# A two-layer graph attention kernel: both projections from half-precision pairs, the end of layer norm on ScalarE, one low-part pass per block of values, and the last batch's second projection pulled ahead

### What is the reference?

```python
def gat_layer(x, mask, W, a_src, a_dst, bias, concat):
    xl = (x @ W).reshape(B, N, H, F)
    asrc = jnp.einsum('bnhf,hf->bnh', xl, a_src)
    adst = jnp.einsum('bnhf,hf->bnh', xl, a_dst)
    e = jax.nn.leaky_relu(asrc[:, :, None, :] + adst[:, None, :, :], 0.2)
    e = jnp.where(mask[..., None], e, -1e9)
    attn = jax.nn.softmax(e, axis=1)
    out = jnp.einsum('bsdh,bshf->bdhf', attn, xl)
    out = out.reshape(B, N, H * F) if concat else out.mean(axis=2)
    return out + bias

mask = (adj > 0) | jnp.eye(N, dtype=bool)[None]
h = jax.nn.elu(gat_layer(x, mask, W1, att_src1, att_dst1, b1, concat=True))   # 256 -> 4 heads x 128
h = gat_layer(h, mask, W2, att_src2, att_dst2, b2, concat=False)              # 512 -> 1 head x 256
out = _layernorm(x + h)                       # (x - mean) / sqrt(var + 1e-5)
```

### What does the change do?

- Both projections work on half-precision pairs. `x`, `W1`, the hidden layer and `W2` are scaled by powers of two and split into a high and a low part; each product becomes three half-precision products. Layer 2 thereby goes from 4 products of 32 bits to 12 of half precision per block (the profile's L469 has two records for each of the 4). The hidden layer needs two passes more per group of four blocks: `high_part_h` on ACT and `low_part_h` on DVE, behind the ELU.
- The low part of layer 1's values is one DVE subtraction per block in place of four; for it ACT writes the scaled values back in place, and makes the high part in one copy more.
- The layer norm's last pass goes from DVE to ACT (`y * rstd + shift`); GpSimd makes three small operations per block in place of one. On DVE residual and statistics now precede the low part.
- In the last batch the second projection is made in two groups of four blocks, in slots 32 and 34, with two banks by turns; the chain of factors of its layer 2 then runs in slots 36 to 39.
- The setup splits `W2`, and takes extremes of `W1`, `W2` and `b1`; ACT takes a sum of squares of each block of `x`. These go into the judgement.

```diff
-        w1 = sb("w1", [P, 2, KC, HF + NA], F32R)
+        w1 = sb("w1", [P, KC, HF + NA])
...
+        hTs = hT[:].rearrange("p h n -> p (h n)").bitcast(F16).rearrange("p (h k n) -> p h k n", h=H, k=2)
+        w2s = w2[:].rearrange("p c v -> p (c v)").bitcast(F16).rearrange("p (c k v) -> p c k v", c=FC, k=2)
...
+            def ends(i):
+
+                return isinstance(i, int) and i == B - 1
+
+            def proj2_blocks(i, L):
+
+                if not ends(i):
+                    return range(L - S1, L - S1 + 1)
+                return {S1: range(0, GB), S1 + 2: range(GB, T)}.get(L, range(0))
+
...
                     for dst, cols in ((dst_a[:, 0:WA], slice(0, WA)), (dst_b[:, 0:HF // 2], slice(WA, HF + NA))):
-                        steps = [(x_part, w_part, c) for x_part, w_part in ((0, 1), (0, 0), (1, 0)) for c in range(KC)]
-                        for k, (x_part, w_part, c) in enumerate(steps):
-                            last = nc.tensor.matmul(dst, xT[:, n % 2, x_part, c, :],
-                                                    w1[:, w_part, c, cols],
-                                                    start=(k == 0), stop=(k == len(steps) - 1))
+                        for c in range(KC):
+                            if not split:
+                                last = nc.tensor.matmul(dst, xT[:, n % 2, c, :], w1[:, c, cols], start=(c == 0), stop=(c == KC - 1))
+                                continue
+                            for k, (x_part, w_part) in enumerate(((0, 1), (0, 0), (1, 0))):
+                                last = nc.tensor.matmul(dst, xTs[:, n % 2, x_part, c, :], w1s[:, c, w_part, cols],
+                                                        start=(c == 0 and k == 0), stop=(c == KC - 1 and k == 2))
...
                     for c in range(FC):
-                        last = nc.tensor.matmul(proj_ps[:, 0:V2W], hT[:, c, n * P:(n + 1) * P], w2[:, c, :],
-                                                start=(c == 0), stop=(c == FC - 1))
+                        if not split:
+                            last = nc.tensor.matmul(proj2_bank(i, n)[:, 0:V2W], hT[:, c, block], w2[:, c, :],
+                                                    start=(c == 0), stop=(c == FC - 1))
+                            continue
+                        for k, (h_part, w_part) in enumerate(((0, 1), (0, 0), (1, 0))):
+                            last = nc.tensor.matmul(proj2_bank(i, n)[:, 0:V2W], hTs[:, c, h_part, block], w2s[:, c, w_part, :],
+                                                    start=(c == 0 and k == 0), stop=(c == FC - 1 and k == 2))
...
+                def high_part_h(i, g):
+                    q, part = g * GB // T, g % (T // GB)
+                    act.wait_ge(h_ready, i * GROUPS + g + 1)
+                    if g == 0 and not first(i, 1):
+                        act.wait_ge(proj2_done, i * T)
+                    nc.scalar.mul(hTs[:, q, 0, part * GB * P:(part + 1) * GB * P], z[:], HSCALE).then_inc(h_high, 1)
...
-                    nc.scalar.copy(xT[:, n % 2, 0, :, :].rearrange("p c n -> p (c n)"), xtr_ps[:, 0:KC * P]).then_inc(xT_high, 1)
+                    whole = xtr_ps[:, 0:KC * P]
+                    if split:
+                        if b * T + n >= 2:
+                            act.wait_ge(x_norms_ready, b * T + n - 1)
+                        nc.scalar.mul(xTs[:, n % 2, 0, :, :].rearrange("p c n -> p (c n)"), whole, XSCALE).then_inc(xT_high, 1)
...
+                def take_x_norms(b, n):
+
+                    q = b * T + n
+                    act.wait_ge(xT_high, q + 1)
+                    if q >= 1:
+                        act.wait_ge(x_norms_ready, q)
+                    nc.scalar.activation(x_squares[:], xTs[:, n % 2, 0, :, :].rearrange("p c n -> p (c n)"), ACT.Square,
+                                         scale=1.0 / XSCALE, accum_out=x_norms[:, q:q + 1]).then_inc(x_norms_ready, 1)
...
-                        last = nc.scalar.activation(dst[:, q, :], raw1[:, n, q * F:(q + 1) * F], ACT.Copy, scale=E1[:, n, q:q + 1])
-                    last.then_inc(v1_hi, 1)
+                        last = nc.scalar.activation(dst[:, q, :], of_head[:, q, :], ACT.Copy, scale=E1[:, n, q:q + 1])
+                    if not split:
+                        last.then_inc(v1_hi, 1)
+                        return
+                    last.then_inc(v1_scaled, 1)
+                    act.wait_ge(v1_scaled, b * T + n + 1)
+                    nc.scalar.copy(v1s[:, n, :, 0, 0:F], of_head).then_inc(v1_hi, 1)
...
+                def layer_norm(i, d):
+                    act.wait_ge(shift_ready, (i - 1) * T + d + 5)
+                    nc.scalar.activation(y[:, d % XR, :], y[:, d % XR, :], ACT.Identity, bias=rstd[:, d % 4, 0:1],
+                                         scale=rstd[:, d % 4, 1:2]).then_inc(y_ready, 1)
...
 +                        if l2 and 0 <= L - S1 - 3 < T:
+                            layer_norm(i, L - S1 - 3)
...
+                        if ends(i) and L > S1:
+                            for n in proj2_blocks(i, L - 1):
+                                copy_raw2(i, n)
...
                 def inverse_deviation(b, d):
-                    pool.wait_ge(var_ready, b * T + d + 1)
+                    q = b * T + d + 1
+                    hold(pool, mv_ready, q)
+                    hold(pool, y_ready, q)
+                    nc.gpsimd.tensor_scalar(rstd[:, d % 4, 0:1], mv[:, d % 4, 1:2], EPS, None, ALU.add).then_inc(var_ready, 1)
+                    hold(pool, var_ready, q)
                     nc.gpsimd.tensor_tensor(rstd[:, d % 4, 1:2], rstd[:, d % 4, 0:1], halfpow[:], ALU.pow).then_inc(rstd_ready, 1)
+                    hold(pool, rstd_ready, q)
+                    nc.gpsimd.tensor_scalar(rstd[:, d % 4, 0:1], mv[:, d % 4, 0:1], rstd[:, d % 4, 1:2], -1.0,
+                                            ALU.mult, ALU.mult).then_inc(shift_ready, 1)
...
                     dve.wait_ge(e_ready, i * GROUPS + g + 1)
+                    if split:
+                        nc.vector.scalar_tensor_tensor(out=z[:], in0=e[:], scalar=-1.0, in1=z[:],
+                                                       op0=ALU.add, op1=ALU.max).then_inc(h_ready, 1)
+                        return
...
+                def low_part_h(i, g):
+                    q, part = g * GB // T, g % (T // GB)
+                    cols = slice(part * GB * P, (part + 1) * GB * P)
+                    dve.wait_ge(h_high, i * GROUPS + g + 1)
+                    nc.vector.scalar_tensor_tensor(out=hTs[:, q, 1, cols], in0=z[:], scalar=HSCALE, in1=hTs[:, q, 0, cols],
+                                                   op0=ALU.mult, op1=ALU.subtract).then_inc(hT_ready, 1)
...
+                def aggregate_moments(i, d):
+
+                    q = (i - 1) * T + d + 1
                     hold(dve, stats_ready, q)
+                    hold(dve, shift_ready, q)
                     nc.vector.bn_aggr(mv[:, d % 4, :], stats[:, d % 4, :]).then_inc(mv_ready, 1)
-                    dve.wait_ge(mv_ready, q)
-                    nc.vector.tensor_scalar(rstd[:, d % 4, 0:1], mv[:, d % 4, 1:2], EPS, None, ALU.add).then_inc(var_ready, 1)
-
-                def layer_norm(i, d):
-                    dve.wait_ge(rstd_ready, (i - 1) * T + d + 1)
-                    nc.vector.tensor_scalar(y[:, d % XR, :], y[:, d % XR, :], mv[:, d % 4, 0:1], rstd[:, d % 4, 1:2],
-                                            ALU.subtract, ALU.mult).then_inc(y_ready, 1)
...
-                    high, low = (xT[:, n % 2, k, :, :].rearrange("p c n -> p (c n)") for k in range(2))
-                    nc.vector.tensor_tensor(low, xtr_ps[:, 0:KC * P], high, ALU.subtract).then_inc(xT_ready, 1)
+                    high, low = (xTs[:, n % 2, k, :, :].rearrange("p c n -> p (c n)") for k in range(2))
+                    nc.vector.scalar_tensor_tensor(out=low, in0=xtr_ps[:, 0:KC * P], scalar=XSCALE, in1=high,
+                                                   op0=ALU.mult, op1=ALU.subtract).then_inc(xT_ready, 1)
...
-                    for q in range(H):
-                        last = nc.vector.scalar_tensor_tensor(out=v1s[:, n, q, 1, 0:F], in0=raw1[:, n, q * F:(q + 1) * F],
-                                                              scalar=E1[:, n, q:q + 1], in1=v1s[:, n, q, 0, 0:F],
-                                                              op0=ALU.mult, op1=ALU.subtract)
-                    last.then_inc(v1_lo, 1)
+                    nc.vector.tensor_tensor(v1s[:, n, :, 1, 0:F], raw1[:, n, :].rearrange("p (h f) -> p h f", h=H),
+                                            v1s[:, n, :, 0, 0:F], ALU.subtract).then_inc(v1_lo, 1)
...
+                            row_max2(B)
+                        if ends(i) and L == L_CHAIN2_LAST + 1:
+                            factors2(B, 1 - par, 4)
                         for n in range(T):
                             if nxt and L == mask_slot(i, n):
...
```

(58 more changed lines are left out.)

232 lines of the change are left out of this document (161 added, 71 removed).

### What did one profiled run look like?

How to read it: one execution, slowest core, us unless ns; L and a number is a source line. 1 busy time by engine, 2 the same in 40 slices (tenths; PEclk the granted TensorE clock), 3 DMA queues, 4 the chain that set the end, 5 groups by cost and what they waited for, 6 DMA issues and landing times.

```text
span 919.4 us, 24270 instructions
## 1 busy us (share of the span) xinstructions
PE 806.8 (88%) x9409; PEld 749.0 (81%) x9409; DVE 759.0 (83%) x1759; ACT 477.8 (52%) x1553; POOL 199.5 (22%) x199
## 2 busy tenths in 40 slices
PE   2558988999989998999989998999989999899682
PEld 1457977998889987999889987998879988888561
DVE  3498849898988989899898989899888989994573
ACT  1835765766437652775537653675537653643300
POOL 0001200220403123130412223130412214102122
PEclk9869999999999999999999999999999999999987
DMA  6433232512145123522145032522145131302112
GB/s 191 139 109 131 71 94 93 165 57 105 52 163 167 26 98 112 171 82 105 47 148 183 18 111 85 196 84 105 41 134 173 36 111 59 99 2 76 49 47 64
DMA packets 46731, 91.87 MB, mean 100 GB/s; under 512 B 5712, under 2 KB 32016, under 8 KB 45584
## 3 DMA queue, kind: packets, MB, share of 16 engines
q1 hardware_dynamic: 46608, 90.23, 29.8%
HBM read 73.27 MB, written 8.55 MB: 89 GB/s over the span
## 4 chain that ended last, share of the span: by engine, by line
DVE 41%; PE 40%; ACT 7%; issue 5%; DMA 3%; POOL 1%; SPq 0%; DVEq 0%; POOLq 0%; ACTq 0%
DVE p L778 17%; PE acc L504 9%; PE acc L505 9%; PE acc L506 9%; DVE v L917 5%; PE proj_ps L469 5%; PE proj_ps L446 3%; DVE v L927 3%; PE misc_ps L446 2%; PE htr_ps L455 2%; DVE y L827 2%; ACT v L648 2%; DVE stats L819 2%; DVE y L812 2%; DVE p L786 2%
## 5 line engine op out<-in xcount | busy, mean ns | idle before, releaser
L504 PE MATMUL acc<-v,p 128*128 128x129 f16 (+1 forms) x2560 | 511.2, 234 | 19.9 <-DVE p L778 12.9
L506 PE MATMUL acc<-v,p 128*128 128x129 f16 (+1 forms) x2560 | 510.5, 233 | 0.0
L505 PE MATMUL acc<-v,p 128*128 128x129 f16 (+1 forms) x2560 | 510.4, 232 | 0.0
L778 DVE SCALAR_TENSOR_TENSOR p<-G,ug,mask 128x1024 f32<-128x1024 f32 x256 | 326.8, 1280 | 5.7 <-DMA G<-g_rows 5.6
L504 PEld LDWEIGHTS acc<-v,p 128*128 128x128 f16 x2560 | 254.7, 99 | 29.1 <-issue 20.4
L505 PEld LDWEIGHTS acc<-v,p 128*128 128x128 f16 x2560 | 253.7, 99 | 15.6
L506 PEld LDWEIGHTS acc<-v,p 128*128 128x128 f16 x2560 | 252.1, 98 | 7.5
L595 ACT ACTIVATE z<-acc,rden 128x128 f32<-128x128 f32 x256 | 93.8, 368 | 134.1 <-DVE rden L791 132.6
L730 POOL TENSOR_SCALAR_AFFINE_SELECT mask<-mask 128x128 int8<-128x128 int8 x64 | 72.2, 1129 | 356.0 <-DVE mask L771 355.9
L724 POOL TENSOR_TENSOR rstd<-rstd,halfpow 128x1 f32<-128x1 f32 x64 | 65.5, 1024 | 300.8 <-DVE rstd L823 300.8
L469 PE MATMUL proj_ps<-w,hT 128*128 128x258 f32 x512 | 122.8, 382 | 7.3 <-ACT raw L666 6.0
(11 more groups left out here) (97 smaller groups left out, 875.0 us busy)
## 6 DMA issues: line engine op xcount, KB each, us to landing
adj<-in_adj_dram SPq DMA_DIRECT2D x64, 512.0 KB, 4.3
G<-g_rows SPq DMA_DIRECT2D x40, 512.0 KB, 4.3
x_t<-in_x_dram SPq DMA_DIRECT2D x64, 128.0 KB, 4.7
mask<-mask SPq DMA_DIRECT2D x8, 1024.0 KB, 6.3
y<-in_x_dram SPq DMA_DIRECT2D x64, 128.0 KB, 3.1
out_dram<-y SPq DMA_DIRECT2D x64, 128.0 KB, 1.7
hT<-in_L_gnn_W_dram SPq DMA_DIRECT2D x2, 256.0 KB, 2.9
w<-in_L_gnn_W_dram SPq DMA_DIRECT2D x1, 512.0 KB, 7.3
```

Source lines behind the costliest of these rows:

```text
L504: nc.tensor.matmul(dst, p_hi, v_lo, start=(s == 0), stop=False)
L505: nc.tensor.matmul(dst, p_hi, v_hi, start=False, stop=False)
L506: return nc.tensor.matmul(dst, p_lo, v_hi, start=False, stop=(s == T - 1))
L778: nc.vector.scalar_tensor_tensor(out=p[:, (par + u) % 2, s, :], in0=G1[:, u % 2, :], scalar=ug1[:, par, 0, s * H + u:s * H + u + 1], in1=m ...
```

### How long did it take before?

| | |
|---|---|
| time, median of 3 runs | 916.14 us (913.95 to 917.0) |
| the profiled execution's own time | 921.16 us |
| its span | 919.4 us |
| PE busy | 806.8 us (88%), 9409 products |
| PEld busy | 749.0 us (81%) |
| DVE busy | 759.0 us (83%) |
| ACT busy | 477.8 us (52%) |
| POOL busy | 199.5 us (22%) |
| chain that ended last, by engine | DVE 41%, PE 40%, ACT 7%, issue 5%, DMA 3% |

### What happened to the run time?

Change in run time: +4.6%.

The change makes the kernel slower: 957.59 us (median of 4 runs, 954.08 to 964.96) where the kernel before takes 915.2 us (913.95 to 917.0) beside it. The ratio is 1.0455, 95% interval 1.0407 to 1.0502; 883 us had been forecast.

The account below looks back on a forecast made before the run. The prediction took TensorE as the mid-kernel bound, VectorE close behind. Its terms: 916 - 27 (second projection) - 8 (first) + 10 (VectorE) + 5 (setup) - 13 (tail) = 883 us, range 865 to 902.

Parts of the forecast that it names:

- VectorE's added pass: Layer-2 groups: a 512-column pass, about 0.69 us; three a batch fall where VectorE is tight, +1.5 us a batch, +10 us.
- a saving on TensorE counts: Mid-kernel, TensorE bounds; twelve half-precision products in the second projection take 1.32 for 1.74 us, 0.42 per block, -27 us.
- The first projection's -8 us: First projection: products at 0.11 for 0.13 us save about 0.15 us per block of twelve, -8 us over the batches.
- The tail: Before the last aggregation: factors made under the last slots, only the row's transfer sticks out, -13 us with longer norm chain.
- The start: Setup: the splits and extremes are some six passes of a thousand columns, +5 us.
- The rival: Layer-2 slots: GpSimd's added operations at the power's cost need over 5 us a slot, about 945 us; slower 0.08.

### Why was the prediction wrong?

883 us were forecast (865 to 902, and 0.88 for faster); the change takes 957.59, 4.6% more than the kernel before. The main cause is one added pass: VectorE's low part of the hidden layer, that is, what the half-precision high part leaves of it. With that pass left out from the second batch on, and all else of the change in place, the kernel takes 917.65 us beside 918.64 for the kernel before (ratio 0.9989 in place of 1.0455, about 43 us). That it is then level and not faster has a second cause, the start: up to slot 32 of the second batch its trace is 19.7 us longer than before, while its five middle batches are 24 us shorter (500.0 for 524.0).

- **The step that failed: VectorE's added pass.** It was priced at its length, 0.69 us, and only in the three groups a batch that fall where VectorE is tight: +10 us. The length was right (0.73 us). Its place was not read. For the group that the batch's first second projection waits for, the pass stands in VectorE's order behind the next batch's weights, and these wait for a transfer; TensorE idles 3.16 us for a result that could have been ready 2 to 3 us sooner, and then takes 2.76 us for a projection of 1.32. Moving the pass of a batch's last two groups ahead of the weights took the ratio from 1.0455 to 1.015, 28 us. Leaving the pass out altogether took another 15 us, for its length and what was left of the wait for it. Eight such passes are 5.8 us of VectorE a batch, and VectorE had no such time to spare: in a stretch of 24.8 us of the changed kernel's middle batch it was busy 24.66 us and TensorE 22.20.
- **That a saving on TensorE counts: wrong for the second projection, right for the first.** The durations were right: 1.32 us a block for 1.74, and 0.68 for 0.78 us for six products of the first projection. But with the projections alone changed, and the pass in its better place, the kernel took 941.73 us (ratio 1.0238). TensorE worked 3.7 us less a batch and a batch lasted 1.8 us more, since VectorE worked 5.1 us more; without VectorE's pass the same kernel took 916.77 us. The forecast had read a stretch in which TensorE is busy 25.00 of 25 us, and carried its bound over to the rest of the batch. In a layer-2 slot of 4.39 us VectorE was busy 4.21, so it had 0.18 us to spare where 0.42 were to be saved. With only the first projection from pairs, which asks for no new pass on VectorE, a batch took 100.0 us for 104.6, and the kernel 897.93 (ratio 0.9764); about 17 us of the 21 are that projection with the order of VectorE's work that goes with it, where -8 had been forecast.
- **The first projection's -8 us: near in its own part, and twice too small in all.** The 0.15 us a block do not follow from the 0.13 and 0.11 us given with them (twelve times 0.02 is 0.24); the trace has 1.34 us for 1.49, since the second six products took 0.71 us and not 0.78. That is 1.2 us a batch, as forecast, and TensorE's busy time fell by 2.6. In the kernel before, TensorE waited twice a batch for VectorE's column maximum of layer 2 (1.26 and 2.27 us in the batch that was read), and the granted clock was 0.83 over the 10 us that hold the second of these waits and the work behind it. With the first projection from pairs the waits fell from 10.7 to 3.4 us in three batches, and the clock there was 1.00. In the batch that was read, the low clock put the starts of the aggregation's products 0.108 us apart, for 0.057, from 367.1 to 370.5 us; half of these 3.4 us is some 1.7, about the other 1.4 us. The shorter waits are more than the idle time that went (1.9 us a batch). Why VectorE has the maximum sooner was not settled. Its later place for the low part of x has probably a share: with that put back, the fastest version took 897.23 us for 892.55, and some 1.1 us more in each middle batch of its trace, though the intervals of the two ratios overlap.
- **The tail: -13 us forecast, nothing measured.** With the last batch not pulled ahead the kernel took 959.14 us, the same. The factors are ready earlier, but their transfer stands behind stores and loads of output blocks in SyncE's queue (ScalarE's copy of the row at 902.5, its transfer issued at 908.9 us), and the last low parts of the values behind the last block's statistics. TensorE idles 13.9 us there, where it idled 11.4 before. With the norm's end back on VectorE and the second projection in 32 bits the pull brought 892.55 us for 895.11, which the intervals do not separate.
- **The start: +5 us forecast, +20.8 us in the trace** up to slot 32 of the second batch. The better place of the low-part pass gives back 2.7 of these. The three causes that could be named (extremes of the weights, values in two ScalarE steps, splitting W2) were moved or undone, and gave 5.7 us in the trace and nothing that the times can tell. With the second projection in 32 bits, the norm's end on VectorE and the same three moves another 8.7 us go, and 3.7 are left; since the norm's end on VectorE alone did not shorten the start, these 8.7 go with the second projection from pairs. Which of its steps costs them is open.
- **The rival was wrong too, though its 945 us is near by luck.** It held that GpSimd's longer norm chain would set the pace of the layer-2 slots with over 5 us a slot. GpSimd's three operations take 1.57 us a block and its bias 1.14, 2.7 us together, and the layer-2 slots hold 3.96 us. With the norm's end back on VectorE the kernel took 953.41 us (ratio 1.0362), some 8.5 us less, most of it in the tail.
- **A wait that was long and did not count.** TensorE waited up to 3.5 us a batch for x, whose load stood behind the last store. With the loads issued earlier the wait went, another for layer 2's factors took its place, and the time stayed (962.27 us, ratio 1.0511 with an interval of 1.0435 to 1.0587).

A 32-bit product of 258 columns takes four times what a half-precision one takes: 1.74 us for four of them, against 1.32 for twelve. The Trainium skill, FP8 and Floating Point Precision, section TensorE Precision Notes, says that a true 32-bit product makes four passes through the array, and this trace agrees. Three passes for four is what the second projection saved, 3.4 us of TensorE a batch, and one pass of VectorE per group, 5.8 us a batch, was more than that.

The fastest version found keeps the half-precision first projection and the second in 32 bits, with the norm on VectorE, one low-part pass from the second batch on, a late fold of W2 and the last batch pulled ahead: 892.55 us, ratio 0.9716 (0.9673 to 0.9759).

### What carries over to other kernels?

Price an added step by its place in the order of its engine as well as by its length: what stands ahead of it and may wait, and who waits for it. A stretch in which one engine is busy all the time says nothing on the neighbouring stretches; before trading that engine's work for another's, add up both per batch, since a saving is kept only as far as the other engine has time to spare where its new work falls. When a wait looks costly, remove it by itself: here TensorE's wait for the low part was worth 28 us, and its wait for x, of about the same length, nothing.

### What was not expected of the hardware?

Behind an idle time of 3.16 us TensorE made twelve half-precision products in 2.76 us, 0.23 us each, where the same products took 0.11 us each in the next slots. The granted clock was 0.50 while they ran (460.40 to 463.16 us), the lower of the two levels, 1.2 for 2.4 GHz; with the low part moved ahead the idle time was 0.31 us, the clock 1.00, and the projection took 1.50 us. An idle time of 3 us cost 1.4 us more on top. The kernel before has the same behind its waits for the column maximum of layer 2, which idle TensorE 1.26 and 2.27 us within six microseconds: from 368 to 370 us, with TensorE busy throughout, the granted clock was 0.50.

GpSimd's addition of epsilon to one column took 0.21 to 0.24 us in 41 of 64 blocks of the changed kernel. In 17 it took 0.94 to 1.03 us: each of these began while VectorE's pass of attention weights ran and ended 0.06 to 0.09 us behind it. The power took 0.57 and up to 1.42 us. The Trainium skill, SBUF — State Buffer, section SBUF: two separate sides, says that GpSimd and VectorE share a pair of ports that the one that starts first holds for a whole instruction while the other blocks, on VectorE's side among others an operation with two inputs in SBUF. The weights' pass has two, the row of factors and the mask, and the trace agrees with it, though no run here separates the ports from other causes.
